# A four-block graph network: message layers written out, bias rows moved, one unit of splitting on GpSimd

**Trace summary.** One profiled execution on the slowest core, in us unless ns is written; L12 is line 12 of the kernel. 1 busy time (PEld: TensorE's weight loads), 2 busy tenths in 40 slices (PEclk: granted clock), 3 DMA queues, 4 the chain that ended last, 5 costly groups with the idle time before them and its releaser, 6 DMA issues.

```text
span 267.2 us, 3812 instructions
## 1 busy us (share of the span) xinstructions
PE 244.4 (91%) x1328; PEld 191.6 (72%) x1339; DVE 212.0 (79%) x449; ACT 122.3 (46%) x174; POOL 16.4 (6%) x32
## 2 busy tenths in 40 slices
PE   8997999999999999999979999899999999779980
PEld 4585877689868986885967959466654788669860
DVE  0886998789978996999996888978645258889965
ACT  3254594829472957324653114841421237257100
POOL 4005700000000000000000000000000000000000
PEclk9999999999999999999997999999999999989995
DMA  7999988863996399999649372035152029000001
GB/s 266 415 328 374 420 308 349 342 213 146 349 359 195 159 353 367 408 417 406 289 162 423 125 272 83 0 145 189 36 224 98 0 70 404 0 2 0 0 1 59
DMA packets 12571, 58.50 MB, mean 219 GB/s; under 512 B 2630, under 2 KB 3078, under 8 KB 12422
## 3 DMA queue, kind: packets, MB, share of 16 engines
q1 hardware_dynamic: 12556, 58.30, 57.3%
HBM read 57.82 MB, written 0.47 MB: 218 GB/s over the span
## 4 chain that ended last, share of the span: by engine, by line
PE 45%; DVE 31%; issue 7%; DMA 7%; ACT 5%; POOL 2%; SPq 1%; DVEq 1%; POOLq 0%; ACTq 0%
PE bank L430 6%; DVE lows L1143 5%; PE bank L602 5%; PE bank L595 5%; DVE nodes L1308 4%; PE bank L597 4%; PE bank L467 4%; DMA row_parts<-parts 4%; PE bank L469 4%; PE bank L471 3%; DVE highs L1341 3%; DMA row<-row_parts 2%; POOL rstd L379 2%; PE bank L412 2%; DVE norm L1204 1%
## 5 line engine op out<-in xcount | busy, mean ns | idle before, releaser
L1143 DVE TENSOR_TENSOR lows<-ring,highs 128x1536 fp32r<-128x1536 f32 x30 | 51.8, 1760 | 0.6 <-ACT highs L908 0.2
L908 ACT CAST highs<-ring 128x1536 fp32r<-128x1536 f32 x30 | 42.6, 1485 | 8.2 <-DMA ring<-in_stream 8.2
L595 PE MATMUL bank<-highs,act_parts 128*128 128x384 f32 x108 | 38.1, 353 | 2.1 <-ACT act_parts L954 0.8
L597 PE MATMUL bank<-lows,act_parts 128*128 128x384 f32 x108 | 36.3, 336 | 0.0
L403 PE MATMUL bank<-warm 128*128 128x512 bf16 x106 | 28.1, 402 | 2.3 <-POOL warm L360 1.3
L430 PE MATMUL bank<-ring,actT 128*128 128x384 f32 x72 | 24.5, 490 | 0.0
L595 PEld LDWEIGHTS bank<-highs,act_parts 128*128 128x128 f32 x108 | 20.3, 188 | 5.6 <-issue 2.1
L973 ACT CAST lows<-ring 128x1536 fp32r<-128x1536 f32 x14 | 20.3, 1487 | 7.7 <-PE bank L471 5.1
L602 PE MATMUL bank<-highs,act_parts 128*128 128x384 f32 x108 | 20.7, 336 | 0.0
L467 PE MATMUL bank<-lows,act_parts 128*128 128x384 f32 x56 | 20.6, 368 | 0.1
L597 PEld LDWEIGHTS bank<-lows,act_parts 128*128 128x128 f32 x108 | 20.3, 188 | 0.0
(11 more groups left out here) (228 smaller groups left out, 437.3 us busy)
## 6 DMA issues: line engine op xcount, KB each, us to landing
ring<-in_stream SPq DMA_DIRECT2D x65, 768.0 KB, 6.9
ring<-in_edge SPq DMA_DIRECT2D x2, 768.0 KB, 8.5
region<-in_att SPq DMA_DIRECT2D x1, 1024.0 KB, 4.4
att_c<-in_att SPq DMA_DIRECT2D x1, 768.0 KB, 16.4
pair<-in_att SPq DMA_DIRECT2D x1, 768.0 KB, 8.9
region<-in_att SPq DMA_DIRECT2D x1, 768.0 KB, 6.2
ring<-in_edge SPq DMA_DIRECT2D x1, 640.0 KB, 10.9
x<-in_x SPq DMA_DIRECT2D x1, 384.0 KB, 3.2
```

Source lines behind the costliest of these rows:

```text
L595: pe.matmul(bank_[:, 0:HALF], high, highs_r[:, b:b + HALF], start=(k == 0), stop=False)
L597: pe.matmul(bank_[:, 0:HALF], high, lows_r[:, b:b + HALF], start=False, stop=False)
L908: act.copy(highs_r[:, u], ring[:, u]).then_inc(sem("weight_high"), 1)
L1143: v.tensor_tensor(lows_r[:, u], ring[:, u], highs_r[:, u].bitcast(F32), ALU.subtract).then_inc(sem("weight_low"), 1)
```

**Old kernel.**

| what | value |
|---|---|
| time, median of 3 runs | 268.48 us (268.25 to 269.64) |
| the profiled execution's own time | 268.96 us |
| its span | 267.2 us |
| TensorE busy | 244.4 us (91%) |
| VectorE busy | 212.0 us (79%) |
| ScalarE busy | 122.3 us (46%) |
| GpSimd busy | 16.4 us (6%) |
| span of layer 1, from 57.80 to 84.80 us: TensorE, VectorE, ScalarE busy | 26.2, 23.9, 17.3 us of 27.0 |
| DMA engines busy in layer 1 | 72%, at 263 GB/s |
| GpSimd memset of 128x1536 | 1.38 us |
| chain of waits, by engine | TensorE 45%, VectorE 31%, issue 7%, DMA 7%, ScalarE 5%, GpSimd 2% |

**Computes.**

```python
nodes = node_features @ Wn.T + bn
edge_proj = edge_features @ We.T + be
for l in range(3):
    msgs = nodes[src] + nodes[dst] + edge_proj
    agg = segment_sum(msgs, dst, num_segments=n)
    combined = concatenate([nodes, agg], axis=-1)
    h = combined @ W1[l].T + b1[l]
    h = relu(_layernorm(h, ln_g[l], ln_b[l]))
    nodes = h @ W2[l].T + b2[l] + nodes
...
# twelve heads of 64 columns
e = leaky_relu(a1[src] + a2[dst])
w = exp(e - m[dst])
alpha = w / maximum(segment_sum(w, dst)[dst], 1e-16)
agg = segment_sum(alpha[:, :, None] * ft[src], dst)
```

**Modification.** The layers' loops are written out in full on each engine. The hidden product and the aggregation take turns in two pairs of PSUM banks. The b1 and b2 rows are put into the banks ahead of the products, while the layernorm runs; the low products of the update go by column parts, both halves of each. A unit counts as free for the next load once its high products are read. GpSimd subtracts the highs of unit 8 of a layer and of unit 2 of the next. ScalarE does the relu with gain and shift of all six chunks and no part of the normalisation. At the start the edge projection is taken in two parts around the node bias rows, and `blka` and `cols` are loaded earlier. The twelve heads go bank by bank (four heads each): ScalarE scales the first two banks, VectorE the third, the keep-warm matmuls between them are fewer, and ScalarE instead of GpSimd writes the spread attention vectors `w_l` and `w_r`. The masks are made in one step each. Cut to its core:

```diff
+def layer_low(l, j):
+
+    if j == REGION - 1:
+        return "pool_low", 2 * l + 1
+    if j == 2 and l > 0:
+        return "pool_low", 2 * l
+    order = [0, 1, 2] if l == 0 else [0, 1]
+    order += [3, 4, 5, 6, 7]
+    return "weight_low", (7 * l + 1 if l else 0) + order.index(j) + 1
+
+
...
@@ -256,7 +270,10 @@
             sp.dma_start(rows_f, rows_in).then_inc(sem("rows_in"), 16)
             load(1, place(1), 1)
             load(2, place(2), 2)
-            for i in range(EDGE_PARTS):
+            load_edges(0)
+            sp.dma_start(blka[:, :], blka_in).then_inc(sem("blka_in"), 16)
+            sp.dma_start(cols[:, :], cols_in).then_inc(sem("cols_in"), 16)
+            for i in range(1, EDGE_PARTS):
                 load_edges(i)
             sp.wait_ge(sem("row_parts"), 1)
             at = col = 0
...
             def layer_read(l, j):
-                sp.wait_ge(sem("hidden_proj" if j < 6 else "update_proj"),
+                sp.wait_ge(sem("hidden_read" if j < 6 else "update_read"),
                            2 * l + 1 + (j // 3 if j < 6 else int(j > 6)))
-                sp.nop(nofuse=True)
                 sp.wait_ge(sem(f"weights{j}_in"), 16 * l + (32 if j < PRELUDE else 16))
-                sp.nop(nofuse=True)
-
-
-            with sp.Fori(0, LAYERS - 1) as l:
+
+            for l in range(LAYERS - 1):
                 for j in range(REGION):
                     layer_read(l, j)
                     load(l * REGION + (PRELUDE + REGION + j), j * UNIT, j)
...
-            pool.wait_ge(sem("edge_sums"), 1)
-            pool.memset(w_l, 0.0).then_inc(sem("w_zero"), 1)
-            pool.memset(w_r, 0.0).then_inc(sem("w_zero"), 1)
-
-            pool.wait_ge(sem("w_zero"), 2)
-            pool.wait_ge(sem("wlr"), 1)
-            for i, w in enumerate((w_l, w_r)):
-                for q in range(2):
-                    s = slice(q * O1, (q + 1) * O1)
-                    pool.tensor_copy(w[s, q:H1:2, :],
-                                     wlr[s, i * H1 + q:(i + 1) * H1:2].unsqueeze(2).broadcast_to([O1, H1 // 2, P])
-                                     ).then_inc(sem("w_lr"), 1)
-                    pool.wait_ge(sem("w_lr"), 2 * i + q + 1)
-            for n in range(LAYERS + 6):
+            def subtract_high(l, j):
+
+                u = slice(j * UNIT, (j + 1) * UNIT)
+                pool.wait_ge(sem("weight_high"), REGION * l + (j + 1))
+                pool.tensor_tensor(lows_r[:, u], ring[:, u], highs_r[:, u].bitcast(F32), ALU.subtract
+                                   ).then_inc(sem("pool_low"), 1)
+
+            for l in range(LAYERS):
+                reciprocal_deviation(l)
+                subtract_high(l, REGION - 1)
+                pool.wait_ge(sem("hid_low"), 2 * (l + 1))
+                subtract_high(l + 1, 2)
+            for n in range(LAYERS, LAYERS + 6):
                 reciprocal_deviation(n)
...
@@ -539,7 +553,6 @@
             pe.wait_ge(sem("cnt"), 1)
             pe.transpose(G[1][:, 0:P], cnt[:, :], ident[:, :]).then_inc(sem("graph_T"), 1)
             edge_lows(1)
-            keep_warm(A[3], W_EDGES)
...
+            def edge_projection(cs):
+
+                for c in cs:
+                    for k in range(2):
+                        o = place(U_WE) + k * D + c * P
+                        mm = pe.matmul(A[2 + c // HC][:, (c % HC) * P:(c % HC + 1) * P], ring[:, o:o + P],
+                                       edge_sumT[:, k, :], start=(k == 0), stop=(k == 1))
+                mm.then_inc(sem("edge_proj"), 1)
+
             keep_warm(T[0], W_EDGES)
-            for half in range(2):
-                pe.wait_ge(sem("rows_ready"), 32)
+            pe.wait_ge(sem("edge_sum"), 1)
+            pe.transpose(G[1][:, 0:P], edge_sum[:, 0:P], ident[:, :])
+            pe.transpose(G[1][:, P:2 * P], edge_sum[:, P:2 * P], ident[:, :]).then_inc(sem("graph_T"), 1)
+            keep_warm(T[0], W_EDGES)
+            pe.wait_ge(sem("edge_sumT"), 1)
+            pe.wait_ge(sem("degB"), 1)
+            pe.wait_ge(sem("wlr"), 1)
+            arrived(U_WE, U_WE)
+            edge_projection(range(HC))
+            keep_warm(T[0], W_ROWS)
+            pe.wait_ge(sem("rows_ready"), 32)
+            for half in range(2):
                 add_row(A[half], "bn", half * HALF, HALF).then_inc(sem("node_proj"), 1)
+            edge_projection(range(HC, KC))
...
-            def split_products(l, bank_, b0, xs, bias, done):
+            def high_products(l, bank_, b0, xs):
                 for k, (high, _, ready, _) in enumerate(xs):
                     b = b0 + k * HALF
@@ -593,15 +611,20 @@
                     if b % UNIT == 0 or k == 0:
                         layer_unit(l, b // UNIT)
                     pe.matmul(bank_[:, 0:HALF], high, highs_r[:, b:b + HALF],
-                              start=(k == 0), stop=False)
-                    pe.matmul(bank_[:, 0:HALF], high, lows_r[:, b:b + HALF],
-                              start=False, stop=False)
-                for k, (_, low, _, ready) in enumerate(xs):
+                              start=False, stop=True, skip_group_check=True)
+                    mm = pe.matmul(bank_[:, 0:HALF], high, lows_r[:, b:b + HALF],
+                                   start=False, stop=True, skip_group_check=True)
+                return mm
+
+            def low_products(bank_, b0, xs, ks):
+
+                for k in ks:
+                    _, low, _, ready = xs[k]
                     b = b0 + k * HALF
                     ready()
-                    pe.matmul(bank_[:, 0:HALF], low, highs_r[:, b:b + HALF],
-                              start=False, stop=False)
-                add_row(bank_, *bias).then_inc(sem(done), 1)
+                    mm = pe.matmul(bank_[:, 0:HALF], low, highs_r[:, b:b + HALF],
+                                   start=False, stop=True, skip_group_check=True)
+                return mm
             def after(*waits):
@@ -618,27 +641,42 @@
                         after(*([("agg_high", 2 * l + (1 + k // HC))] if k % HC == 0 else [])),
                         after(*([("agg_low", 2 * l + (1 + k // HC))] if k % HC == 0 else []))) for k in range(KC)]
                 for half in range(2):
-                    split_products(l, A[half], half * 2 * KC * HALF, xs, ("b1", l * D + half * HALF, HALF),
-                                   "hidden_proj")
-                keep_warm(A[2], W_NORM)
+                    b0 = half * 2 * KC * HALF
+                    high_products(l, hidden_banks[l][half], b0, xs).then_inc(sem("hidden_read"), 1)
+                    low_products(hidden_banks[l][half], b0, xs, range(2 * KC)).then_inc(sem("hidden_proj"), 1)
+                first_rows(A[2:4], "b2", l * D, HALF, stop=True)
+                if l + 1 < LAYERS:
+                    first_rows(spare_banks[l], "b1", (l + 1) * D, HALF, stop=True)
+                keep_warm(T[0], W_NORM - (5 if l + 1 < LAYERS else 3))
                 for c in range(KC):
                     if c < 2:
-                        pe.wait_ge(sem("hidden_norm_a"), 2 * l + (c + 1))
+                        pe.wait_ge(sem("hidden_norm"), HC * l + (c + 1))
                     if c == HC:
-                        pe.wait_ge(sem("hidden_norm_b"), l + 1)
-                    pe.transpose(T[c // HC][:, (c % HC) * P:(c % HC + 1) * P], norm[:, c * P:(c + 1) * P],
-                                 ident[:, :]).then_inc(sem("hidT_psum"), 1)
+                        pe.wait_ge(sem("hidden_norm"), HC * l + HC)
+                    if c < 2 and l + 1 < LAYERS:
+
+                        mm = pe.matmul(chunk_bank[l][c], norm[:, c * P:(c + 1) * P], ident[:, :],
+                                       start=False, stop=True, skip_group_check=True)
+                    else:
+                        mm = pe.transpose(chunk_bank[l][c], norm[:, c * P:(c + 1) * P], ident[:, :])
+                    mm.then_inc(sem("hidT_psum"), 1)
                 xs = [(hid_high[:, k, :], hid_low[:, k, :],
-                       after(("hid_high_a", HC * l + (k + 1)) if k < HC else ("hid_high_b", l + 1)),
+                       after(("hid_high", KC * l + (k + 1))),
                        after(("hid_low", 2 * l + (1 + k // HC)))) for k in range(KC)]
                 for half in range(2):
-                    split_products(l, A[2 + half], (2 * 2 * KC + half * KC) * HALF, xs,
-                                   ("b2", l * D + half * HALF, HALF), "update_proj")
-
+                    high_products(l, A[2 + half], (2 * 2 * KC + half * KC) * HALF, xs).then_inc(sem("update_read"), 1)
+                for part_ in range(2):
+                    for half in range(2):
+                        mm = low_products(A[2 + half], (2 * 2 * KC + half * KC) * HALF, xs,
+                                          range(part_ * HC, (part_ + 1) * HC))
+                        if part_ == 1:
+                            mm.then_inc(sem("update_proj"), 1)
+
+            first_rows(hidden_banks[0], "b1", 0, HALF, stop=True)
```

(212 more changed lines are left out.)

77 lines of the change are left out of this document (19 added, 58 removed).

**Forecast.** TensorE was taken to set the pace in the message layers. Rows 4.4, normalisation 1.2, start 1.9 and heads 0.8 us sum to 8.3, or 260.2 us; 0.7 us for GpSimd gives 260.9, 8 in 10 between 257.5 and 264.5 us.

**After the run.** Change in run time: -2.9%.

The changed kernel takes 260.76 us (median of 10 runs, 258.64 to 261.15) against 268.3 us before (median of 10, 266.72 to 272.5): ratio 0.971, 95% interval 0.9675 to 0.9745. That is 7.5 us less. The profiled execution took 258.66 us, with a span of 256.9 us.

The account below looks back on a forecast made before the run.

Parts of the forecast that it names:

- the largest term: Layers: four bias rows a layer, about 0.37 us each, leave TensorE's path; 1.45 us a layer, 4.4 us in all.
- the start: Before and in layer 0: edge projection moved, two waits gone, blka loaded earlier; 1.9 us, part of it lost to transfers.
- two waits that go: Layer 0: TensorE's waits of 0.64 us for the aggregate and 0.61 us for VectorE's lows were to vanish.
- The twelve heads: Heads: ScalarE takes two banks of scaling, each costing VectorE 0.88 us, and aggregation overlaps the last bank; 0.8 us saved.
- The normalisation: Layers, statistics to first update product: starting on the first 128-column chunk without shift factor saves 0.7 us; net 0.4 a layer.
- VectorE's subtraction of unit 1: Layers: low_part of unit 1, now behind the node addition, gives back 0.3 us of the normalisation's saving.
- a loss of 0.7 us: Allowance for GpSimd, whose subtraction of a unit has no row, only a memset of that size (1.38 us).
- The fear behind the other side of the forecast: Layers: GpSimd subtractions of 7 us or more hold update products 3 us and the next third unit; 271 us, slower 0.04.
- the 4 us allowed: Layers: GpSimd's subtraction of a unit must be done about 4 us after the deviation.
- freed 2 us earlier: Layers: weights freed 2 us earlier should keep transfers ahead; no separate saving given.

**Why the prediction was right, and where it was not.**

The forecast was 260.9 us with a range of 257.5 to 264.5; measured were 260.76 us. The mechanism of the largest term was right. That the sum came so near is luck in part, since its terms were off in both directions.

The main cause of the gain, and its largest part, is that the three-row matmuls of the layers' biases, four a layer, left TensorE's path for the time of the layernorm, in which TensorE waits anyway. With them put back behind their products the kernel took 263.93 us for 260.76, so they are worth 3.2 of the 7.5 us. The prediction said 4.4 us, twelve times 0.37 us. The size was too large: where TensorE waits for VectorE, a row hides. In layer 1 the rows cost 0.7 us, in layer 2 1.3 us.

The prediction took the start for 1.9 us, for moving the edge projection, two waits that go and an earlier load. Layer 0's hidden product starts 0.7 us earlier (29.05 for 29.76 us) and is 1.65 us shorter, of which 0.74 us are its two bias rows: 1.6 us without them. With the edge projection put back alone the kernel took 261.75 us, 1.0 us more. TensorE's wait of 0.64 us for the aggregate went as forecast, though it did not come back with the edge projection; that for the low parts from VectorE did not go, it grew from 0.61 to 0.76 us. What the earlier load is worth was not tried.

The twelve heads were taken for 0.8 us and gave 1.6 us in the traces, 20.9 for 22.5 us. With their old order put back alone the trace lost 1.7 us, but the median only 0.3 us (261.03 for 260.76 us). In the traces the overlap is the undersized term: ScalarE scales two banks, of which each took VectorE 0.87 us, and VectorE's sums start 2.0 us sooner, behind exponentials that no longer queue behind ScalarE's copies of all three banks. These two were not tried apart.

The normalisation was taken for a net 1.2 us: 0.7 us a layer, less 0.3 us for VectorE's subtraction of unit 1, which moved behind the node addition. This step failed. From the statistics to the first update product pass 3.47 us for 3.83 us in layers 1 and 2, so the gain is 0.36 us and not 0.7. The moved subtraction took 2.99 us beside GpSimd for 1.75 us alone, and TensorE waited 1.47 us for it in layer 1 and 0.22 us in layer 2. With GpSimd's subtractions back on VectorE that wait in layer 1 was 0.23 us, near the 0.3 us: what the prediction lacked is GpSimd's hold on VectorE.

GpSimd was entered as a loss of 0.7 us. It is a gain of about 1.8 us: with its six subtractions on VectorE the kernel took 262.59 us. The fear behind the other side of the forecast, that one subtraction takes 7 us or more and holds the update products, came to nothing: one takes 3.47 us, within the 4 us allowed. What was missed is who else waits: a subtraction of VectorE is held until GpSimd is through, so 10.5 us of handed-over work saved it 2.9 us.

The prediction had the units of the ring freed 2 us earlier, said that this keeps the transfers ahead, and gave it no price. With the units freed late alone the kernel took 263.47 us, 2.7 us more: three copies stood in ScalarE's queue ahead of the relu, and TensorE waited 2.08 us for that. With only one copy ahead of it that wait was gone and layer 1 took the same 26.66 us, but the kernel still took 262.53 us, as GpSimd started later and held VectorE again. So the earlier freeing is worth something only together with the three early copies, and then about 2 us or more, by two differences of medians that are themselves rough.

These values must not be added up to the 7.5 us. Rows 3.2, GpSimd 1.8, edge projection 1.0 and heads 0.3 us (1.7 in the trace) make 6.3 or 7.7 us, but with the late freeing it is 9 us or more, since the parts act on each other. What writing the loops out and the shorter normalisation are worth was not tried alone.

**What to carry to other kernels.**

A small matmul that stands between the last product and whoever waits for it costs up to its whole turn (0.37 us in the kernel before, from the turn of the last product to the next product), and less where TensorE waits there anyway; put it ahead of the products, into time in which the engine waits. When work goes to GpSimd, ask which VectorE instructions with two SBUF operands will meet it, and let it run beside those that read PSUM. A copy made early sits in front of all that follows in its engine's queue: it is only safe while its transfer is sure to have landed.

**What the runs showed of the hardware that was not expected.**

VectorE's subtraction with both operands in SBUF took 2.43, 2.99 and 3.65 us when it met GpSimd's, and 4.64 us with the units freed late and one copy of ScalarE ahead of the relu. It had started 2.66, 2.11, 1.43 and 0.44 us behind GpSimd's and each time ended 1.61 or 1.62 us after it, nearly its full 1.75 us: it is held, not slowed. Its 0.56 us instructions with one PSUM operand ran beside GpSimd's at their usual length.

TensorE's waits of 2.08 and 2.23 us in two of the kernels were followed by stretches at 0.62 and 0.63 of the clock, and waits of 1.88 and 1.78 us in the attention by 0.72 in the trace before and 1.00 in the one after, with the same work. The rows here show only that much; what decides between the two is open. A fall need not cost time: with the old order of the heads, 6.4 us late in the kernel ran at 0.73 and were as long as at full clock, as TensorE did not set the pace there.
